# Two of sixteen score tiles reduced by a scan whose second operand ScalarE copies out of PSUM

### What does this kernel compute?

```python
xn = layernorm(x)                                   # x: 2 x 1024 x 512, float32
q, k, v = split(xn @ qkvw + qkvb)                   # 32 heads of 16
scores = einsum('bhqd,bhkd->bhqk', q, k) / sqrt(16) # 2 x 32 x 1024 x 1024
ctx = einsum('bhqk,bhkd->bhqd', softmax(scores), v)
attn = ctx @ ow + ob
gate, up = split(xn @ dequant(qweight_gu))          # 4-bit weights, 512 x 2752
ffn = (silu(gate) * up) @ dequant(qweight_down)     # 1376 x 512
out = x + attn + ffn
```

### What does the change do?

Tiles 6 and 14 of each unit are no longer reduced by `tensor_reduce` over 1024 columns. ScalarE copies the upper 512 columns of such a tile from PSUM to SBUF (`copy_half`), between the third and the fourth exponential of a step. VectorE then runs `tensor_tensor_scan` over the lower 512 columns in PSUM and the copy, with maximum as both operations; the last element of the scan is the maximum of the row. GpSimd negates that element into `negmax` before it splits the unit's maxima. The copy of the finished sums is moved from behind the second exponential of a step to behind the third. At the start of attention ScalarE also waits, behind its first four exponentials, for the stores of the stage before.

```diff
+SHARED = (6, 14)
+def shared_until(r):
+    return sum(1 for i in range(LEAD, r) if i % PASS in SHARED)
...
+        copied = sb("copied", [P, BANK], FP32)
+        running = sb("running", [P, len(SHARED), BANK], FP32)
...
             def split(u):
                 pool.wait_ge(t["max_done"], (u + 1) * PASS)
+                for i, r in enumerate(SHARED):
+                    if u * PASS + r >= LEAD:
+                        nc.gpsimd.tensor_scalar(m[:, r:r + 1], running[:, i, BANK - 1:BANK], -1.0, 0.0, ALU.mult, ALU.add).then_inc(negated, 1)
+                pool.wait_ge(negated, shared_until((u + 1) * PASS))
...
+            def copy_half(r):
+                act.wait_ge(t["scores_ready"], r + 1)
+                nc.scalar.activation(copied[:, :], psM[:, r % 2, BANK:], ACT.Copy).then_inc(half_copied, 1)
+
             exps(0, 0, HG)
+            for s in range(4):
+                act.wait_ge(t["parts_stored"][s], PARTS_STORES)
+            for s in range(2):
+                act.wait_ge(t["v_stored"][s], V_STORES)
             for k in range(STEPS):
...
+                if k + 1 < STEPS:
+                    exps(k + 1, 2, 3)
                 if s == 0 and u > 0:
                     copy_sums(u - 1)
+                ahead = LEAD + 2 * (k + 1)
+                if ahead % PASS in SHARED and ahead < UNITS * PASS:
+                    copy_half(ahead)
                 if k + 1 < STEPS:
-                    exps(k + 1, 2, HG)
+                    exps(k + 1, 3, HG)
...
+            def running_maximum(r):
+                v.wait_ge(half_copied, shared_until(r + 1))
+                nc.vector.tensor_tensor_scan(running[:, SHARED.index(r % PASS)], psM[:, r % 2, 0:BANK], copied[:, :], -3.0e38,
+                                             ALU.max, ALU.max).then_inc(max_done, 1)
...
-                            if not (last and r >= UPB * PASS):
+                            whole = n * (UPB * PASS) + r
+                            if last and r >= UPB * PASS:
+                                continue
+                            if r % PASS in SHARED:
+                                running_maximum(whole)
+                            else:
                                 maximum(nc, v, t, n * (UPB * PASS), r)
```

More of the change, by code:

```diff
@@ L817, in attention @@
         z_loaded = sem("z_loaded")
+        half_copied, negated = sem("half_copied"), sem("negated")
         widened, centred, weighed, high_done, low_done = sem("widened"), sem("centred"), sem("weighed"), sem("high_done"), sem("low_done")
```

### What does the profiler show before the change?

The page is one execution under the profiler, slowest core; times in us unless marked ns, Lnnn a source line. Parts: engine busy times, 40 slices in busy tenths (PEclk is TensorE's granted clock), DMA queues, the critical chain, the costliest instruction groups (busy, mean ns, idle before and its releaser), DMA issues. The chain is left out here.

```text
span 1178.0 us, 22003 instructions
## 1 busy us (share of the span) xinstructions
PE 1129.4 (96%) x8832; PEld 394.6 (33%) x8832; DVE 799.6 (68%) x883; ACT 715.8 (61%) x1299; POOL 304.1 (26%) x329
## 2 busy tenths in 40 slices
PE   7899999999999999999999999999999999999998
PEld 5344432222222222222222222224444444444443
DVE  6785578999999999999999999703512412331331
ACT  3442346999999999999999999972301301310220
POOL 2345554787863524342000000005200000000000
PEclk8999999999999999999999999999999999999999
DMA  8587833333422122221211011016120020020000
GB/s 263 151 193 154 218 96 120 110 121 112 127 81 79 48 72 83 77 63 32 56 48 55 20 47 47 20 33 227 30 61 18 0 89 18 0 80 27 0 0 36
DMA packets 64099, 91.55 MB, mean 78 GB/s; under 512 B 25304, under 2 KB 33784, under 8 KB 64016
## 3 DMA queue, kind: packets, MB, share of 16 engines
q1 hardware_dynamic: 55936, 64.64, 18.7%
q0 software_dynamic: 6272, 25.41, 7.3%
q10 hardware_dynamic: 1808, 0.35, 0.2%
HBM read 64.25 MB, written 25.82 MB: 76 GB/s over the span
## 5 line engine op out<-in xcount | busy, mean ns | idle before, releaser
L146 DVE TENSOR_REDUCE negmax<-psM 128x1 f32<-128x1024 f32 x512 | 583.6, 1213 | 28.6 <-PE psM L137 28.6
L917 ACT ACTIVATE probs<-psE 128x512 f32<-128x512 f32 x1024 | 545.7, 596 | 10.4 <-PE psE L976 7.7
L976 PE MATMUL psE<-qa,ka 50*128 50x512 f16 x1024 | 316.7, 383 | 22.8 <-ACT probs L917 21.6
L990 PE MATMUL psV<-probs,va 128*17 128x256 f32 x4096 | 322.9, 386 | 0.0
L137 PE MATMUL psM<-ka,qa 48*128 48x512 f16 x1024 | 303.1, 382 | 3.5 <-DVE negmax L146 3.4
L1106 ACT ACTIVATE gated<-psG,sc 128x512 f32<-128x512 f32 (+1 forms) x44 | 30.2, 686 | 211.7 <-PE psU L1178 211.7
L976 PEld LDWEIGHTS psE<-qa,ka 50*128 50x128 f16 x1024 | 65.1, 93 | 261.4 <-ACT probs L917 233.1
L990 PEld LDWEIGHTS psV<-probs,va 128*17 128x17 f32 x4096 | 70.5, 95 | 187.7 <-issue 107.9
L1178 PE MATMUL psG<-xT,wgu 128*128 (+1 forms) x528 | 121.1, 379 | 1.8 <-DVEq L1120 1.8
L1178 PE MATMUL psU<-xT,wgu 128*128 (+1 forms) x528 | 121.1, 379 | 0.0
L1190 PE MATMUL psD<-wd,hT 128*128 128x512 f16 (+1 forms) x528 | 115.3, 379 | 0.0
(11 more groups left out here) (124 smaller groups left out, 756.8 us busy)
## 6 DMA issues: line engine op xcount, KB each, us to landing
qk_dram<-parts SPq DMA_DIRECT2D x32, 256.0 KB, 3.5
sums_dram<-pv_out SPq DMA_DIRECT2D x32, 256.0 KB, 2.0
qa<-qk_dram SPq DMA_DIRECT2D x96, 64.0 KB, 2.3
ka<-qk_dram SPq DMA_DIRECT2D x96, 64.0 KB, 2.3
words<-in_L_ffn_qweight_gu POOLq DMA_DIRECT2D x8, 688.0 KB, 7.2
v_dram<-vst SPq DMA_DIRECT2D x16, 272.0 KB, 4.7
va<-v_dram SPq DMA_DIRECT2D x16, 272.0 KB, 3.2
y<-in_L_attn_x SPq DMA_DIRECT2D x4, 1024.0 KB, 11.8
```

The costliest lines, as they stand in the source:

```text
L146: nc.vector.tensor_reduce(t["negmax"][:, (r // PASS) % 2, r % PASS:r % PASS + 1], t["psM"][:, r % 2], axis=AX.X, op=ALU.max, negate=True). ...
L917: nc.scalar.activation(probs[:, k % 3, i], psE[:, exp_slot(k, i) % RING], ACT.Exp, scale=HD ** -0.5).then_inc(ring_free, 1)
L976: nc.tensor.matmul(psE[:, ring_slot(exp_slot(k, i))], ka[row:row + AUG, par, pair, s * P:(s + 1) * P], qa[row:row + AUG, par, pair, half * ...
L990: last = nc.tensor.matmul(psV[32 * i:32 * i + VW, cols], va[:, u // QH % 2, s, i * VW:(i + 1) * VW], probs[:, k % 3, TURN.index(i), cols], ...
```

### What were the times without the change?

| | us |
|---|---|
| median of three runs | 1177.06 |
| the profiled execution, its time | 1179.79 |
| its span | 1178.0 |
| TensorE (PE) busy | 1129.4 (96%) |
| VectorE (DVE) busy | 799.6 (68%) |
| ScalarE (ACT) busy | 715.8 (61%) |
| GpSimd (POOL) busy | 304.1 (26%) |

### What did the forecast say?

The prediction took ScalarE to bound attention. 61 x 1.1 us for half copies less 31 x 0.5 us for sums' copies gave about +50 us at full waits, +14 us with none; taking most waits as real, 1220 us, range 1189 to 1243 us.

### Faster or slower?

Run time went up by 3.1%.

The changed kernel takes 1216.34 us (median of four runs, 1215.97 to 1219.07) beside 1177.39 us for the kernel before: a ratio of 1.0314, with a 95% interval of 1.0256 to 1.0373. It is 39 us slower.

The account below looks back on a forecast made before the run.

Parts of the forecast that it names:

- Slower, 1220 us, 1189 to 1243 us: Whole kernel: forecast 1220 us, range 1189 to 1243 us; chances slower 0.90, within 0.2% 0.04, faster 0.06.
- Each half copy waits between nothing and 0.8 us, taken as 0.6 us: ScalarE behind a step's third exponential: each half copy waits for its scores, +1.2 us a unit for two.
- The sums' copy, one exponential later, waits 0.3 us; -0.5 us a unit: ScalarE in attention: moved behind one more exponential, the sums' copy keeps 0.3 of its 0.81 us wait, -0.5 us a unit.
- ScalarE sets the pace, and work given to it is paid: Attention: ScalarE fills a unit of 18.81 us, so two half copies of about 0.49 us each add +1.0 us.
- The sum: Attention: about +1.6 us a unit; over 61 tiles and 31 sums' copies +50 us at full waits, +14 us with none.
- the ring of three banks: Banks between TensorE and ScalarE's exponentials: claimed to catch some of the half copies' waits, most of them staying real.
- The scan's own length hardly matters: VectorE on the shared tiles: the scan's duration matters little, as VectorE gets more time per tile than before.
- Work taken from VectorE buys nothing: VectorE in attention: nearly full with 16 reductions of 1.2 us, but not holding ScalarE, so relieving it gains nothing.

### Why the prediction came out, and which of its steps did not

The main cause of the measured 39 us is a wait in ScalarE's program order. ScalarE copies half of a score tile right behind the third exponential of a step, at about the moment when TensorE begins that tile. It stands idle for 0.67 us on average in front of each of the 61 copies, with the next exponential behind it, and TensorE, which has three banks to write to, stops: it idles for 39.3 us in front of its products for the exponentials, against 1.9 us where only the sums' copy is moved and no half tile is copied. Shown by two kernels that differ in one line: with copies of an SBUF tile that wait for nothing, in place of the half copies, the kernel took 1173.05 us, with the same copies behind the wait for the scores 1220.19 us, and VectorE waits for a copy in neither.

- **Slower, 1220 us, 1189 to 1243 us.** Measured 1216.34 us, slower by 39 us. Direction and size were right.
- **Each half copy waits between nothing and 0.8 us, taken as 0.6 us.** Right in length: 0.59 and 0.72 us. It came from the order of TensorE's work: a copy placed at this spot asks for a product that is issued later than the one the sums' copy waited 0.81 us for.
- **The sums' copy, one exponential later, waits 0.3 us; -0.5 us a unit.** About right: it waits 0.21 us. With this part alone the kernel took 1162.88 us, 14 us less. Most units then take 18.21 us in place of 18.81 us, the whole 0.60 us of shorter wait; some are longer.
- **ScalarE sets the pace, and work given to it is paid, 0.49 us for each copy, 30 us in all.** This step was wrong. Copies of an SBUF tile without a wait cost 10 us over the sums' copy moved alone (1173.05 against 1162.88 us), not 30. In the kernel before, ScalarE's row of 16 exponentials in 8.64 us looks full, but its pace is that at which results come: (8.64 - 0.60) / 15 = 0.54 us, and TensorE's half step, which makes two of these results, is 1.09 us. Right behind a wait, with results lying ready, four exponentials took 2.06 us in the changed kernel, (2.06 - 0.60) / 3 = 0.49 us each. So ScalarE had some 0.05 us of slack in each exponential. It hides in the busy rows, because an operation of 0.60 us overlaps the next one, which can start 0.49 us behind it, and so a start that comes up to 0.1 us late leaves no gap. These rows of TensorE in the kernel before show the half step:

```profile
549.77 0.39 PE L976 MATMUL psE<-qa,ka 50*128 50x512 f16 x1
...
550.87 0.39 PE L976 MATMUL psE<-qa,ka 50*128 50x512 f16 x1
...
551.96 0.39 PE L976 MATMUL psE<-qa,ka 50*128 50x512 f16 x1
```

- **The sum came out because the errors cancelled, which is luck.** The terms were about +30 us for the copies' time, +37 us for their waits and -16 us for the sums, and the forecast of 1220 us took off some 7 us more, as the ring of three banks was to catch some of the waits. Measured one by one the terms are +10, +47 and -14 us. The copies' own time was priced too high, and what the waits cost too low: 47 us for 41.0 us of idle time on ScalarE, so nothing shows that the ring caught any. The likely reason, read from the trace of the changed kernel alone, is that TensorE then stops and its next half step is long as well (1.79 and 1.36 us in place of 1.09 us).
- **"The scan's own length hardly matters."** Right for the changed kernel. With the scans and without the copies it took 1161.83 us, about the same as with the sums' copy moved alone (1162.88 us). The reason given, that VectorE gets more time per tile, was incomplete, though. The scan is 1223 ns against 1219 ns for the reduction of twice as many columns, so VectorE is spared no work at all. It isn't the second operand: another operation of this trace on two tiles of 512 columns, one of them in PSUM, takes 750 ns. The Trainium skill ("DVE: opcode table, instruction layouts, handler registers and perf-mode slots", 6. Datapath and trigger behaviour) states that the built-in scan feeds its result back to an earlier stage and runs at half throughput; this trace agrees, as 512 positions of the scan take the time of 1024 columns of the reduction. The row of the other operation:

```profile
L1181 DVE SCALAR_TENSOR_TENSOR y<-psD,sc,y 128x512 f32 x16 | 12.0, 750 | 94.5 <-PE psD L1226 94.5
```

- **"Work taken from VectorE buys nothing."** Not tested, as the scan takes nothing from VectorE. In the kernel before, VectorE's gap of 0.62 us a unit fits it. But as soon as the sums' copy no longer stalls, VectorE reduces without a break (36 tiles in 41.28 us) and has next to no room. With the half copy one exponential later (1187.70 us) VectorE's waits for the copy, 0.55 and 0.35 us a unit, are by the trace what its unit of 19.15 us has beyond VectorE's own work.

Left open: whether the 1.09 us of a half step is TensorE's own time for its products or the round trip through the three banks. For some waits of its weight loads the rows name an exponential, for others nothing, and no run separated the two. Whether VectorE or TensorE limits the kernel with the sums' copy moved alone is open too.

### What carries over to other kernels?

Before an engine is given a helper operation, look at where in its program order the operation's input becomes ready: an instruction that waits holds back everything behind it, and here one exponential's place was worth 29 us (1216.34 to 1187.70 us) at the same work. Measure a substitute operation before it is built in; half as many positions are no gain where each takes twice the time. A change of two parts is worth trying in parts: the moved copy of the sums alone made this kernel 14 us faster.

### What was not expected?

ScalarE's busy row over the steady stretch was full and yet had room for two more copies a unit at less than half of their time (0.44 us for two of 0.52 us). And VectorE had hardly any slack behind ScalarE: taking 0.60 us of wait out of a unit of 18.81 us was enough to close the gap in VectorE's row.
